# A DLRM tower on one core: layer 0 as four row slices by 128 pattern rows with squares from ScalarE, gathered rows transposed as they lie, and products cut into pieces of two tiles

## The chip, the core and the metric

One core of one Trainium2 chip runs the whole program. Its engines are TensorE (PE; its weight loads are listed apart as PEld), VectorE (DVE), ScalarE (ACT), GpSimd (POOL) and SyncE (SP), which here only issues transfers; sixteen DMA engines carry those between DRAM and the core's SBUF. Engines meet through semaphores. The metric is the device time of one launch in microseconds, as the median of several launches. All numbers are fp32.

## The reference

For each of 2048 samples, 32 ids pick one row of 16 numbers from each of 32 tables. Three layers of a compressed interaction follow, and a small dense tower ends it.

```
e  = stack([tbl_m[ids[:, m]] for m in range(32)], axis=1)          # (B, M, D) = (2048, 32, 16)
x0 = xk = e
for W in (W0, W1, W2):                                             # (32, 32, 64), (32, 64, 64), (32, 64, 64)
    xk = relu(einsum('bmd,bhd,mhk->bkd', x0, xk, W))
    outs.append(sum(xk, axis=2))                                   # over the 16 dims
h = concat(outs + [dense_ctx], axis=1)                             # 3 * 64 + 16 = 208
y = relu(relu(h @ W_top1 + b_top1) @ W_top2 + b_top2) @ W_top3
```

So each layer multiplies every field of `x0` by every field of its input, element by element, and sums the products with weights. In layer 0 both factors are `x0`: a product of fields a and b stands twice (with weights W0[a, b] and W0[b, a]), and a field times itself once.

## The kernel before

**Tiling.** The 2048 samples are 16 tiles of 128, and each tile is two steps: step s takes 8 of the 16 dims of tile s // 2, as 1024 columns (8 dims by 128 samples, in two chunks of 512). There are 32 steps. In one step, every layer's product is made for 128 partitions at a time: one "tile" of products is 128 partitions by 1024 columns, and TensorE multiplies it with a 128 by 64 block of weights, once for each chunk, into one of two PSUM banks `acc` (the two chunks fill its two halves of 64 partitions).

**The two factors.** One factor is a window of pattern rows. `rows_dram`, in DRAM, holds 136 rows per step, row r being field r % 8 + 8 * (r // 32 % 4) (`row_field`, L59); window t is rows t to t + 127, so that eight windows show every partition all the fields it needs. The windows are loaded into `rep_a` (windows 0 to 4, three buffers, in two transfers of 3 and 2 windows) and `rep_b` (windows 5 to 7, two buffers, one transfer). The other factor stands in PSUM or SBUF: in layer 0 the 32 fields four times over (`x0_ps`: the bank pair `tr`, or `s_ps` for step 1); in layers 1 and 2 the 64 rows of the layer's input twice over, once as they are (`x_ps`) and once with their halves of 32 rows swapped (`s_ps` for VectorE, `s_sb` in SBUF for GpSimd). Layer 0 needs 5 tiles, layers 1 and 2 need 16 each (8 of x, 8 of s).

**Who makes the products.** VectorE makes them into a ring of three slots of up to three tiles (L330); GpSimd makes four tiles of layer 1 and three of layer 2 straight into `pool_prod` (L291). The tables say which, and where TensorE takes GpSimd's:

```
L29  POOL_TILES = {1: (0, 4), 2: (5, 3)}
L30  POOL_SLOT = {1: 3, 2: 0}
L33  SLOTS = {0: (("c", 0, 3), ("c", 3, 2)),
L34           1: (("x", 0, 3), ("x", 3, 2), ("x", 5, 3), ("s", 4, 1), ("s", 5, 3)),
L35           2: (("x", 0, 3), ("x", 3, 2), ("x", 5, 3), ("s", 0, 3), ("s", 3, 2))}
```

**The order.** It is written out by hand and is the same on VectorE and TensorE: in iteration s of the main loop come layer 1 of step s, layer 0 of step s + 1, layer 2 of step s - 1 (`ORDER`, L42). VectorE also sums over dims: `z01` at L340 in every even iteration, `z2` at L347 in every fourth, each between the x and the s products of layer 1.

**The rows.** GpSimd gathers the embedding rows with one indirect DMA per table and tile (L270): 32 each for tiles 0 and 1 at the start, and then 16 in each iteration, behind the two products. ScalarE copies half of the dims of `emb`, in an order with dims outside and each field four times over, into `emb4` (`copy_emb`, L486), TensorE transposes that in eight pieces into `x0_ps` (L385), ScalarE copies the result to SBUF (`x0t`, L495), and SP stores it as rows, with four DMAs of 32 rows and one of 8 (L175, L176), waits for them (`rows_stored`), and loads `rep_a` of step s + 2 (L185). `rep_b` of step s + 1 is loaded (L189) as soon as VectorE is through with the x products of layer 2 of step s - 1, ahead of the store in SP's order.

**ScalarE** takes the sums out of `acc` with the relu (`keep_x`, L510), makes the swapped copy `s_sb` (`keep_s`, L522, four pieces of 32 partitions), shows both in PSUM (L531, L538), and spreads the results for the sums over dims (L546, L562).

The dense tower follows the last step; its weights and inputs lie in buffers that are free by then.

## Time and profile before

| | |
|---|---|
| median of 3 launches | 1289.43 us (1288.3 to 1289.97) |
| the profiled launch, its own time | 1288.96 us |
| its span in the trace | 1287.2 us |
| PE busy | 1135.4 us (88% of the span) |
| DVE busy | 1106.8 us (86%) |
| POOL busy | 987.1 us (77%) |
| ACT busy | 859.1 us (67%) |
| DMA | 162.96 MB, mean 127 GB/s |
| granted TensorE clock | 0.993 of full speed |

A profile has one execution. "Busy" leaves out the time in which an engine issues a DMA or handles a semaphore; GpSimd's gathers are counted, the gap between two of them is not. A row of the timeline has the start, the length, the engine, the line of the kernel, and in brackets how long the engine had been idle and what ended that.

### The profile page before, as it was taken

The numbers are of one execution on the slowest core, as the hardware profiler recorded it, in microseconds if no ns is written. First come the engines' busy times: TensorE is split into PE (matmuls) and PEld (weight loads), VectorE is DVE, ScalarE is ACT, GpSimd is POOL, SyncE is SP. The second block draws the span as 40 slices with busy tenths as digits, with TensorE's granted clock in tenths as the row PEclk, the third lists the DMA queues.
The fourth block names the chain that finished last, engine by engine and source line by source line (L and its number), as shares of the span: only waits on it lengthen the run. The fifth ranks groups of instructions, "written<-read, shape, count | busy, mean of one in ns | idle before, by whom it ended". The sixth has DMA issues, their size and how long they took to land.

```text
span 1287.2 us, 13650 instructions
## 1 busy us (share of the span) xinstructions
PE 1135.4 (88%) x5136; PEld 388.8 (30%) x5136; DVE 1106.8 (86%) x409; ACT 859.1 (67%) x861; POOL 987.1 (77%) x582
## 2 busy tenths in 40 slices
PE   0158999999999999999999999999999999999898
PEld 0012333333333333333333333333333333333243
DVE  0057999999999999999999999999999999999800
ACT  0145887777777778777777777778777777776342
POOL 7788888888888888888888888888888887444200
PEclk9989999999999999999999999999999999999999
DMA  2353443333334444433433344443333334333000
GB/s 49 104 203 103 154 153 131 114 136 143 140 112 155 154 153 154 153 120 108 146 144 123 135 152 154 155 155 128 114 136 143 136 115 153 150 150 104 27 7 0
DMA packets 44185, 162.96 MB, mean 127 GB/s; under 512 B 14580, under 2 KB 26612, under 8 KB 31816
## 3 DMA queue, kind: packets, MB, share of 16 engines
q1 hardware_dynamic: 27736, 157.87, 32.0%
q0 software_dynamic: 16384, 4.23, 3.0%
q8 instruction: 40, 0.66, 0.2%
q14 instruction: 25, 0.20, 0.0%
HBM read 142.64 MB, written 19.41 MB: 126 GB/s over the span
## 4 chain that ended last, share of the span: by engine, by line
POOL 31%; PE 26%; ACT 24%; issue 12%; DMA 3%; DVE 2%; SPq 1%; ACTq 0%; DVEq 0%; POOLq 0%
PE acc L391 21%; POOL pool_prod L291 19%; POOL emb L270 12%; ACT x_sb L510 9%; ACT s_sb L522 6%; ACT emb L486 4%; ACT x0t L495 2%; DMA rows_dram<-x0t 2%; ACT x_ps L531 2%; DVE slot L330 2%; PE s_ps L467 1%; DMA rep_a<-rows_dram 1%; SPq L175 1%; PE x_ps L467 1%; PE tr L467 1%
## 5 line engine op out<-in xcount | busy, mean ns | idle before, releaser
L391 PE MATMUL acc<-slot,w_sb 128*64 128x512 f32 x3840 | 856.5, 598 | 42.4 <-DVE slot L330 42.2
L270 POOL DMA_INDIRECT emb<-in_tbl,ids_sb x512 | 485.2, 948 | 152.8 <-issue 151.0
L391 PEld LDWEIGHTS acc<-slot,w_sb 128*64 128x64 f32 x3840 | 272.9, 138 | 593.3 <-issue 530.2
L330 DVE TENSOR_TENSOR slot<-x_ps,rep_a 128x3072 f32<-128x3072 f32 (+1 forms) x128 | 355.2, 2816 | 6.4 <-ACT x_ps L531 3.9
L291 POOL TENSOR_TENSOR pool_prod<-s_sb,rep_a 128x4096 f32<-128x4096 f32 x32 | 286.5, 8952 | 49.7 <-ACT s_sb L522 49.3
L522 ACT ACTIVATE s_sb<-x_sb 32x1024 f32<-32x1024 f32 x256 | 270.0, 1055 | 4.1
L510 ACT ACTIVATE x_sb<-acc 64x512 f32<-64x512 f32 x256 | 151.6, 592 | 169.0 <-PE acc L391 166.1
L330 DVE TENSOR_TENSOR slot<-s_ps,rep_a 128x3072 f32<-128x3072 f32 (+2 forms) x98 | 222.2, 2295 | 35.8 <-PE acc L391 16.4
L391 PE MATMUL acc<-pool_prod,w_sb 128*64 128x512 f32 x896 | 206.0, 599 | 53.1 <-POOL pool_prod L291 53.1
L330 DVE TENSOR_TENSOR slot<-tr,rep_a 128x3072 f32<-128x3072 f32 (+1 forms) x62 | 172.7, 2816 | 67.9 <-DMA rep_a<-rows_dram 56.9
L291 POOL TENSOR_TENSOR pool_prod<-s_sb,rep_b 128x3072 f32<-128x3072 f32 x32 | 216.5, 6765 | 14.4 <-ACT s_sb L522 14.4
L330 DVE TENSOR_TENSOR slot<-x_ps,rep_b 128x3072 f32<-128x3072 f32 x64 | 214.3, 3348 | 0.3 <-PE acc L391 0.3
L546 ACT ACTIVATE relu<-x_sb 64x1024 f32<-64x1024 f32 x64 | 127.2, 1987 | 18.5 <-DVE z L340 17.5
L538 ACT ACTIVATE s_ps<-s_sb 128x1024 f32<-128x1024 f32 x64 | 68.0, 1063 | 78.1 <-DVE slot L330 78.1
L391 PEld LDWEIGHTS acc<-pool_prod,w_sb 128*64 128x64 f32 x896 | 62.6, 138 | 190.6 <-issue 112.8
L330 DVE TENSOR_TENSOR slot<-s_ps,rep_b 128x3072 f32<-128x3072 f32 x32 | 107.1, 3348 | 2.0 <-PE acc L391 2.0
L531 ACT ACTIVATE x_ps<-x_sb 128x1024 f32<-128x1024 f32 x64 | 65.8, 1029 | 42.8 <-DVE slot L330 42.0
L486 ACT ACTIVATE emb<-emb 128x1024 f32<-128x1024 f32 x32 | 63.4, 1981 | 42.6 <-DMA emb<-in_tbl,ids_sb 41.9
L562 ACT ACTIVATE relu<-acc 64x512 f32<-64x512 f32 x64 | 67.9, 1060 | 21.7 <-PE acc L391 20.9
L385 PE MATMUL tr<-ident,emb 128*128 128x128 f32 x248 | 34.7, 284 | 47.9 <-ACT emb L486 47.9
L385 PEld LDWEIGHTS tr<-ident,emb 128*128 128x128 f32 x248 | 27.3, 143 | 72.2 <-issue 69.4
L340 DVE TENSOR_REDUCE z<-relu 128x128 f32<-128x2048 f32 x16 | 36.4, 2276 | 0.0
(40 smaller groups left out, 163.3 us busy)
## 6 DMA issues: line engine op xcount, KB each, us to landing
rep_a<-rows_dram SPq DMA_DIRECT2D x32, 1536.0 KB, 5.7
rep_b<-rows_dram SPq DMA_DIRECT2D x32, 1536.0 KB, 6.0
rep_a<-rows_dram SPq DMA_DIRECT2D x32, 1024.0 KB, 8.0
rows_dram<-x0t SPq DMA_DIRECT2D x128, 128.0 KB
emb<-in_tbl,ids_sb POOLq DMA_INDIRECT x512
w_sb<-in_W SPq DMA_DIRECT2D x2, 512.0 KB, 4.7
rows_dram<-x0t SPq DMA_DIRECT2D x32, 32.0 KB
z_dram<-z SPq DMA_DIRECT2D x16, 64.0 KB, 3.6
```

Source lines behind the costliest of these rows:

```text
L270: nc.gpsimd.indirect_dma_start(emb[i % 2][:, m, :], None, tables[m][:, :], bass.IndirectOffsetOnAxis(ap=ids_sb[:, i % IDS, m:m + 1], axis= ...
L291: nc.gpsimd.tensor_tensor(pool_prod[layer][:, :, :, :], s_sb[layer][:, :, :].unsqueeze(2).broadcast_to([P, 2, n, CH]), rep_tiles(s, t, n), ...
L330: nc.vector.tensor_tensor(slots[n % NSLOT][:, :, 0:width, :], x[:, :, :].unsqueeze(2).broadcast_to([P, 2, width, CH]), rep_tiles(s, t, wid ...
L385: last = nc.tensor.transpose(x0_ps[s][:, c, P * d:P * (d + 1)], of, ident[:, :])
L391: last = nc.tensor.matmul(bank[H * c:H * c + H, :], weight, moving[:, c, :], start=start, stop=stop)
L486: nc.scalar.activation(emb4[:, :, :, :], emb[i % 2][:, :, d:d + D // 2].rearrange("p m d -> p d m").unsqueeze(2) .broadcast_to([P, D // 2, ...
L510: last = nc.scalar.activation(x_sb[layer][H * half:H * half + H, c, :], bank[H * c:H * c + H, :], ACT.Relu)
L522: last = nc.scalar.activation(s_sb[layer][QUAD * quad:QUAD * (quad + 1), :, :], x_sb[layer][of:of + QUAD, :, :], ACT.Copy)
L531: nc.scalar.activation(x_ps[:, :, :], x_sb[layer][:, :, :], ACT.Copy).then_inc(x_ready[layer], 1)
L538: nc.scalar.activation(s_ps[:, :, :], s_sb[layer][:, :, :], ACT.Copy).then_inc(s_ready[layer], 1)
L546: nc.scalar.activation(relu01[H * layer:H * layer + H, :, d:d + 2 * DC].rearrange("k b d -> k d b"), x_sb[layer + 1][0:H, :, :].rearrange( ...
L562: last = nc.scalar.activation(relu2[H * half:H * half + H, :, d:d + DC].rearrange("k b d -> k d b"), bank[H * c:H * c + H, :].rearrange("k ...
```

## The change

Six edits, which hang together:

1. **Layer 0** is 4 windows instead of 5, and its other factor is new: `partner`, 128 rows that are read back from `rows_dram` so that partition p meets every pair of different fields within four windows (`partner_row`); host code gives each pair its weight W0[a, b] + W0[b, a] once and zero where it comes again. The 32 squares are made by ScalarE (`square`, from the first 32 partner rows, which are the 32 fields) and go to TensorE as a tile of 32 partitions ahead of the four others. `partner` has one SBUF buffer; ScalarE copies it to PSUM (`show_partner`) where VectorE reads it, as `x0_ps` was read.
2. **Transposes**: TensorE transposes `emb` as it was gathered, eight fields by 16 dims at a time, four pieces per tile (both steps at once) instead of eight per step. `copy_emb` and `emb4` go.
3. **`rows_dram`** has rows of 2048 columns (both steps of a tile). It is written once per tile, in iteration s even, by four DMAs of 128 partitions by 4 by 128 elements and one of 128 by 128. Windows and partner rows of one step are read as runs of 1024 elements.
4. **Partner rows**: seven DMAs per step (of 32, 8, 24, 16, 16, 24 and 8 rows), issued on SP ahead of the loads of `rep_a`; those of step 0 on ScalarE's queue. They wait until the partner rows of the step before are shown and squared.
5. **Pieces**: windows 0 to 3 are `rep_a`, 4 to 7 `rep_b`, each loaded in two transfers of two windows; VectorE makes two tiles at a time into a ring of four slots.
6. **GpSimd** makes two tiles of layer 1 and four of layer 2, six instead of seven. VectorE still makes 30: 4 + 14 + 12 instead of 5 + 12 + 13.

Tower weights move to other free buffers, and their two loads wait a little longer.

The core of the diff:

```
-A_TILES = 5
+A_TILES = 4
-A_GROUPS = ((0, 3), (3, 2))
+GROUPS = ((0, 2), (2, 2))
-POOL_TILES = {1: (0, 4), 2: (5, 3)}
-POOL_SLOT = {1: 3, 2: 0}
-SLOT_TILES = 3
-NSLOT = 3
+POOL_TILES = {1: (0, 2), 2: (4, 4)}
+POOL_SLOT = {1: 4, 2: 0}
+SLOT_TILES = 2
+NSLOT = 4
+TR_SLOT = {1: 5, 2: 2}
...
+PARTNER_BLOCKS = tuple((g, lo, hi, shift) for g in range(P // QUAD)
+                       for lo, hi, shift in ((0, g, 0), (g, P // QUAD, 1)) if lo < hi)
...
+        def partner_rows(s, lo, hi, shift):
+            return bass.AP(tensor=rows_dram.tensor,
+                           offset=(ROWS * (s // 2 % 2) + QUAD * lo + FB - shift) * TCOLS + COLS * (s % 2),
+                           ap=[[QUAD * TCOLS, hi - lo], [TCOLS, FB], [1, COLS]])
...
+                for n in range(QUAD // FB):
+                    sp.dma_start(bass.AP(tensor=rows_dram.tensor, offset=(ROWS * (i % 2) + FB * n) * TCOLS,
+                                         ap=[[P, P], [QUAD * TCOLS, M // FB], [1, P]]),
+                                 x0t[:, :, :]).then_inc(rows_stored, 16)
...
-                if s + 2 < STEPS:
-                    store_rows(s + 2)
+                if s % 2 == 0 and s + 2 < STEPS:
+                    store_rows(s // 2 + 1)
+                    sp.wait_ge(rows_stored, 16 * ROWS_DMAS * (s // 2 + 2))
                 if s + 2 < STEPS:
-                    sp.wait_ge(rows_stored, 16 * ROWS_DMAS * (s + 3))
-                    for g in range(len(A_GROUPS)):
+                    load_partner(s + 2)
+                    for g in range(len(GROUPS)):
...
+                if layer == 0:
+                    pe.wait_ge(squared, s + 1)
+                    pair_tile(bank, w0_own_sb[:, :], squares, True, False)
+                    first = False
...
+            def show_partner(s):
+
+                act.wait_ge(partner_in, 16 * len(PARTNER_BLOCKS) * (s + 1))
+                if s != 1:
+                    act.wait_ge(x0t_ready, s // 2 + 1)
+                if s >= 2:
+                    act.wait_ge(slot_full, slots_end(0, 0 if s == 2 else s - 1))
+                nc.scalar.activation(partner_ps[s][:, :, :], partner[:, :, :], ACT.Copy).then_inc(partner_shown, 1)
+
+            def square(s):
+
+                act.wait_ge(partner_in, 16 * len(PARTNER_BLOCKS) * (s + 1))
+                if s >= 1:
+                    act.wait_ge(slot_used, FIRST_SLOT[0, s - 1] + 1)
+                nc.scalar.activation(squares[:, :, :], partner[0:M, :, :], ACT.Square).then_inc(squared, 1)
...
                     keep_relu2(s - 2)
+                if s + 1 < STEPS:
+                    show_partner(s + 1)
+                    square(s + 1)
                 show_x(2, s - 1, (1, s) if s < STEPS else (2, s - 2))
...
-                if s + 2 < STEPS:
-                    copy_emb(s + 2)
...
-                if s + 2 < STEPS:
-                    take_x0(s + 2)
+                if s % 2 == 0 and s + 2 < STEPS:
+                    take_x0t(s // 2 + 1)
```

**SP's transfers, one iteration.** Before, in each iteration: the load of `rep_b`, five stores of rows, two loads of `rep_a`.

```order
L189 DMA rep_b<-rows_dram 128x3072 [waits pool_full2,slot_full]
L175 DMA rows_dram<-x0t 4x8x1024 [waits rep_b1_in,x0_ready,rep_a2_in1,rep_a2_in0]
L175 DMA rows_dram<-x0t 4x8x1024 x3
L176 DMA rows_dram<-x0t 8x1024
L185 DMA rep_a<-rows_dram 128x3072 [waits slot_full,rows_stored]
L185 DMA rep_a<-rows_dram 128x2048 [waits slot_full]
```

In the changed kernel, in an even iteration (an odd one has the same without the five rows of `rows_dram<-x0t`, and without the wait for `rows_stored`):

```order
L215 DMA rep_b<-rows_dram 128x2x1024 [waits pool_full2,slot_full]
L215 DMA rep_b<-rows_dram 128x2x1024
L196 DMA rows_dram<-x0t 128x4x128 [waits rep_a2_in0,partner_in,rep_b1_in0,rep_b0_in1,rep_a2_in1,rep_a1_in1,rep_b1_in1,rep_b0_in0,x0t_ready,rep_a1_in0]
L196 DMA rows_dram<-x0t 128x4x128 x3
L199 DMA rows_dram<-x0t 128x128
L224 DMA partner<-rows_dram 32x1x1024 [waits squared,partner_shown,rows_stored]
L224 DMA partner<-rows_dram 8x1024
L224 DMA partner<-rows_dram 24x1x1024
L224 DMA partner<-rows_dram 16x1x1024 x2
L224 DMA partner<-rows_dram 24x1x1024
L224 DMA partner<-rows_dram 8x1024
L210 DMA rep_a<-rows_dram 128x2x1024 [waits slot_full] x2
```

The seven partner transfers now stand between the stores and the loads of `rep_a`, and the loads of `rep_b` are two of two windows instead of one of three.

**VectorE, one iteration without a sum.** Before it is 12 products: layer 1 (x three, s two), layer 0 (`tr`, two), layer 2 (x three, s two).

```order
L330 TENSOR_TENSOR slot<-x_ps,rep_a 128x3072 [waits x_ready1,slot_used]
L330 TENSOR_TENSOR slot<-x_ps,rep_a 128x2x1024 [waits x_ready1,slot_used]
L330 TENSOR_TENSOR slot<-x_ps,rep_b 128x3072 [waits x_ready1,rep_b1_in,slot_used]
L330 TENSOR_TENSOR slot<-s_ps,rep_a 128x2x512 [waits s_ready1,slot_used]
L330 TENSOR_TENSOR slot<-s_ps,rep_b 128x3072 [waits s_ready1,slot_used]
L330 TENSOR_TENSOR slot<-tr,rep_a 128x3072 [waits rep_a1_in0,x0_ready,slot_used]
L330 TENSOR_TENSOR slot<-tr,rep_a 128x2x1024 [waits rep_a1_in1,x0_ready,slot_used]
L330 TENSOR_TENSOR slot<-x_ps,rep_a 128x3072 [waits x_ready2,slot_used]
L330 TENSOR_TENSOR slot<-x_ps,rep_a 128x2x1024 [waits x_ready2,slot_used]
L330 TENSOR_TENSOR slot<-x_ps,rep_b 128x3072 [waits x_ready2,slot_used]
L330 TENSOR_TENSOR slot<-s_ps,rep_a 128x3072 [waits s_ready2,slot_used]
L330 TENSOR_TENSOR slot<-s_ps,rep_a 128x2x1024 [waits s_ready2,slot_used]
```

In the changed kernel, the iteration after the one above, with its sum at the fifth place:

```order
L373 TENSOR_TENSOR slot<-x_ps,rep_a 128x2048 [waits x_ready1,slot_used] x2
L373 TENSOR_TENSOR slot<-x_ps,rep_b 128x2048 [waits x_ready1,rep_b0_in0,slot_used]
L373 TENSOR_TENSOR slot<-x_ps,rep_b 128x2048 [waits x_ready1,rep_b0_in1,slot_used]
L383 TENSOR_REDUCE z<-relu 128x128 [waits z01_stored,relu1_kept,relu0_kept]
L373 TENSOR_TENSOR slot<-s_ps,rep_a 128x2048 [waits s_ready1,slot_used]
L373 TENSOR_TENSOR slot<-s_ps,rep_b 128x2048 [waits s_ready1,slot_used] x2
L373 TENSOR_TENSOR slot<-tr,rep_a 128x2048 [waits rep_a1_in0,partner_shown,slot_used]
L373 TENSOR_TENSOR slot<-tr,rep_a 128x2048 [waits rep_a1_in1,partner_shown,slot_used]
L373 TENSOR_TENSOR slot<-x_ps,rep_a 128x2048 [waits x_ready2,slot_used] x2
L373 TENSOR_TENSOR slot<-x_ps,rep_b 128x2048 [waits x_ready2,slot_used] x2
L373 TENSOR_TENSOR slot<-s_ps,rep_a 128x2048 [waits s_ready2,slot_used] x2
```

Apart from the sum it is 15 products of two tiles, and the layer-0 products wait for `partner_shown` and a `rep_a` transfer, where they waited for `x0_ready` and a `rep_a` transfer.

**GpSimd, one iteration.** Before, the two products have 4096 and 3072 elements per partition, and 16 gathers follow.

```order
L291 TENSOR_TENSOR pool_prod<-s_sb,rep_b 128x3072 [waits pool_used2,s_kept2,rep_b1_in]
L270 DMA emb<-in_tbl,ids_sb 128x16 [waits emb_copied,ids_in3]
L270 DMA emb<-in_tbl,ids_sb 128x16 x15
L291 TENSOR_TENSOR pool_prod<-s_sb,rep_a 128x4096 [waits s_kept1,pool_used1,rep_a0_in1,rep_a0_in0]
L291 TENSOR_TENSOR pool_prod<-s_sb,rep_b 128x3072 [waits pool_used2,s_kept2,rep_b0_in]
```

In the changed kernel:

```order
L334 TENSOR_TENSOR pool_prod<-s_sb,rep_a 128x2048 [waits pool_used1,s_kept1,rep_a2_in0]
L334 TENSOR_TENSOR pool_prod<-s_sb,rep_b 128x4096 [waits s_kept2,pool_used2,rep_b1_in1,rep_b1_in0]
L313 DMA emb<-in_tbl,ids_sb 128x16 [waits transposed,ids_in3]
L313 DMA emb<-in_tbl,ids_sb 128x16 x15
L334 TENSOR_TENSOR pool_prod<-s_sb,rep_a 128x2048 [waits pool_used1,s_kept1,rep_a0_in0]
```

They now have 2048 and 4096 elements, and the gathers wait for the transposes of an earlier tile instead of ScalarE's copy.

## Rows read from the trace of the kernel before

**Rows 1.** Page, busy time: engine, us, share of the span, instructions.

```profile
PE 1135.4 (88%) x5136; PEld 388.8 (30%) x5136; DVE 1106.8 (86%) x409; ACT 859.1 (67%) x861; POOL 987.1 (77%) x582
```

**Rows 2.** Timeline of GpSimd: start, length (us), line, operands, and [idle before].

```profile
82.43 8.92 POOL L291 TENSOR_TENSOR pool_prod<-s_sb,rep_a 128x4096 f32<-128x4096 f32 x1
...
111.25 8.89 POOL L291 TENSOR_TENSOR pool_prod<-s_sb,rep_a 128x4096 f32<-128x4096 f32 x1
...
1071.63 8.97 POOL L291 TENSOR_TENSOR pool_prod<-s_sb,rep_a 128x4096 f32<-128x4096 f32 x1
...
1099.14 8.97 POOL L291 TENSOR_TENSOR pool_prod<-s_sb,rep_a 128x4096 f32<-128x4096 f32 x1 [11.84 <-ACT s_sb L522]
```

**Rows 3.** Waits of the whole run: who for whom, us in total, times, longest.

```profile
POOL pool_prod L291 <- ACT s_sb L522: 63.7, 4, 19.3
...
PE acc L391 <- POOL pool_prod L291: 53.1, 28, 5.1
```

**Rows 4.** Groups of instructions on GpSimd: count, busy us, mean ns, idle before.

```profile
L270 POOL DMA_INDIRECT emb<-in_tbl,ids_sb x512 | 485.2, 948 | 152.8 <-issue 151.0 <-DMA ids_sb<-in_ids 1.2 <-ACT s_sb L522 0.6
L291 POOL TENSOR_TENSOR pool_prod<-s_sb,rep_a 128x4096 f32<-128x4096 f32 x32 | 286.5, 8952 | 49.7 <-ACT s_sb L522 49.3
L291 POOL TENSOR_TENSOR pool_prod<-s_sb,rep_b 128x3072 f32<-128x3072 f32 x32 | 216.5, 6765 | 14.4 <-ACT s_sb L522 14.4
```

**Rows 5.** Timeline of VectorE near the end, after the last gather.

```profile
1111.43 2.28 DVE L347 TENSOR_REDUCE z<-relu 128x128 f32<-128x2048 f32 x1
1113.62 1.21 DVE L330 TENSOR_TENSOR slot<-s_ps,rep_a 128x1024 f32<-128x1024 f32 x1
1114.75 3.35 DVE L330 TENSOR_TENSOR slot<-s_ps,rep_b 128x3072 f32<-128x3072 f32 x1
1118.01 5.54 DVE L330 TENSOR_TENSOR slot<-tr,rep_a 128x3072 f32<-128x3072 f32 x2
...
1132.20 5.54 DVE L330 TENSOR_TENSOR slot<-s_ps,rep_a 128x3072 f32<-128x3072 f32 x2
1137.67 5.54 DVE L330 TENSOR_TENSOR slot<-x_ps,rep_a 128x3072 f32<-128x3072 f32 x2
...
1172.63 5.54 DVE L330 TENSOR_TENSOR slot<-x_ps,rep_a 128x3072 f32<-128x3072 f32 x2
```

**Rows 6.** Timeline of TensorE in one iteration: eight transposes, sixty matmuls in a row.

```profile
634.65 1.09 PE L385 MATMUL tr<-ident,emb 128*128 128x128 f32 x8
635.67 13.10 PE L391 MATMUL acc<-slot,w_sb 128*64 128x512 f32 x60
```

**Rows 7.** Groups on ScalarE, columns as in rows 4.

```profile
L522 ACT ACTIVATE s_sb<-x_sb 32x1024 f32<-32x1024 f32 x256 | 270.0, 1055 | 4.1
...
L538 ACT ACTIVATE s_ps<-s_sb 128x1024 f32<-128x1024 f32 x64 | 68.0, 1063 | 78.1 <-DVE slot L330 78.1
...
L486 ACT ACTIVATE emb<-emb 128x1024 f32<-128x1024 f32 x32 | 63.4, 1981 | 42.6 <-DMA emb<-in_tbl,ids_sb 41.9
L495 ACT ACTIVATE x0t<-tr 128x1024 f32<-128x1024 f32 x31 | 31.8, 1025 | 2.9 <-PE tr L385 2.1
```

**Rows 8.** Timeline of SP's queue near the end: load of `rep_b`, stores, load of `rep_a`.

```profile
1132.31 0.32 SPq L189 DMA_DIRECT2D rep_b<-rows_dram  x1
1133.88 2.61 SPq L175 DMA_DIRECT2D rows_dram<-x0t  x4
...
1144.11 0.80 SPq L185 DMA_DIRECT2D rep_a<-rows_dram  x2
```

**Rows 9.** Page, DMA issues: count, KB of one, median us from issue to landing.

```profile
rep_a<-rows_dram SPq DMA_DIRECT2D x32, 1536.0 KB, 5.7
```

**Rows 10.** Busy time by stretch; the last two columns: share of 16 DMA engines, GB/s.

```profile
604.50:609.50 5.00, 5.00 (x26) 1.65 (x24) 5.00 (x3) 4.95 (x5) 4.07 (x5) 1.00 0.35 102
612.00:618.00 6.00, 3.97 (x18) 0.92 (x14) 6.00 (x4) 3.34 (x4) 6.00 (x1) 1.00 0.96 402
1205.20:1205.30 0.10, 0.10 (x2) 0.00 (x0) 0.00 (x0) 0.10 (x1) 0.00 (x0) 1.00 0.55 164
```

More of the change, by code:

```diff
@@ L79, in cin @@
         emb = [sb(f"emb{q}", [P, M, D]) for q in range(2)]
-        emb4 = sb("emb4", [P, D // 2, P // M, M])
-        x0t = sb("x0t", [P, COLS])
+        x0t = sb("x0t", [P, M // FB, P])
+        partner = sb("partner", [P, 2, CH])
+        squares = sb("squares", [M, 2, CH])
         rep_a = [sb(f"rep_a{n}", [P, A_TILES, COLS]) for n in range(NA)]
@@ L112, in cin @@
         tr = ps("tr", [P, 2, CH])
-        x0_ps = [s_ps if s == 1 else tr for s in range(STEPS)]
+        partner_ps = [s_ps if s == 1 else tr for s in range(STEPS)]
         mlp_banks = [bank[:, c, :] for bank in (tr, x_ps, s_ps) for c in range(2)]
@@ L565, in keep_relu2 @@
                 last.then_inc(relu2_kept, 1)
-            copy_emb(0)
-            take_x0(0)
-            copy_emb(1)
-            take_x0(1)
+            take_x0t(0)
+            act.wait_ge(rows_stored, 16 * ROWS_DMAS)
+            for g, lo, hi, shift in PARTNER_BLOCKS:
+                act.dma_start(partner[QUAD * g + FB * lo:QUAD * g + FB * hi, :, :].rearrange("p c n -> p (c n)"),
+                              partner_rows(0, lo, hi, shift)).then_inc(partner_in, 16)
+            show_partner(0)
+            square(0)
+            show_partner(1)
+            square(1)
             keep_x(1, 0)
@@ L576, in _ @@
             keep_x(1, 1)
-            copy_emb(2)
             keep_s(1, 1)
-            take_x0(2)
+            take_x0t(1)
             show_x(1, 1, (1, 0))
@@ L633 @@
     window = row_field(np.arange(P)[:, None] + np.arange(WIN)[None, :])
-    own = np.broadcast_to(np.arange(P)[:, None] % M, window.shape)
+    mine = row_field(partner_row(np.arange(P)))
+    first, both = {}, np.zeros((P, A_TILES, 2), np.int64)
+    zero = np.concatenate([w0.reshape(M * M, H), np.zeros((1, H), w0.dtype)])
+    for t in range(A_TILES):
+        for p in range(P):
+            a, b = int(mine[p]), int(window[p, t])
+            seen = first.setdefault((min(a, b), max(a, b)), (p, t)) != (p, t)
+            both[p, t] = (M * M, M * M) if seen else (M * a + b, M * b + a)
     as_is = np.broadcast_to(np.arange(P)[:, None] % H, window.shape)
@@ L643 @@
         **{k: np.ascontiguousarray(inputs[k]) for k in ("W_top1", "b_top1", "W_top2", "b_top2", "W_top3")},
[L644 to L645 removed]
+        "w0_pair": np.ascontiguousarray(zero[both[:, :, 0]]),
+        "w0_swap": np.ascontiguousarray(zero[both[:, :, 1]]),
+        "w0_own": np.ascontiguousarray(w0[mine[0:M], mine[0:M]]),
         "W1": np.ascontiguousarray(np.asarray(inputs["L0_rec_W1"])[windows, of]),
```

168 lines of the change are left out of this document (88 added, 80 removed).

## The prediction

> **What bounds the kernel now.** I read the page first, then the timeline of each engine, then the waits. The page names no bound: four engines are busy 67% to 88% of the span [rows 1]. GpSimd's figure, 77%, misleads, because the gap between two gathers isn't counted: 151.0 us over 512 gathers is 0.295 us each, so one gather takes 0.948 + 0.295 = 1.24 us [rows 4]. An iteration has 16 of them (19.9 us) and two products (8.95 + 6.77 us), 35.6 us together. That is the pace of the kernel: the layer-1 product starts at 111.25 and, 27 iterations later, at 1071.63, or 35.57 us apart, with no idle time; the first bracket comes at 1099.14, when the gathers have ended [rows 2]. GpSimd waited for its input only four times, while TensorE waited 28 times for GpSimd [rows 3]. So **GpSimd sets the pace** from the start to 1071.63.
>
> What comes next shows after the gathers: VectorE's iteration from 1137.67 to 1172.63 is 34.96 us without a bracket, one sum of 2.19 us (1111.43 to 1113.62) in it [rows 5]. So VectorE is at most 0.6 us behind GpSimd.
>
> **The change part by part**, by the steady iteration first.
>
> *GpSimd.* A tile costs 8.952 - 6.765 = 2.19 us [rows 4]. One tile fewer: 35.57 - 2.19 = 33.38 us.
>
> *VectorE.* From start to start, one tile takes 1.13 us and three take 3.26 [rows 5]: 1.065 a tile and 0.065 an instruction. Thirty tiles stay; 15 products of two, at 2.20, are 33.0 us, against 34.96 - 2.19 = 32.77 before. The sums (16 and 8 in 32 iterations) add 0.75 x 2.19 = 1.64. VectorE's mean iteration becomes **34.64 us**: GpSimd falls behind it by 1.26, and the most to be had is 35.57 - 34.64 = 0.93 us an iteration.
>
> *TensorE.* Sixty matmuls are fifteen tiles in 13.10 us [rows 6], 0.873 a tile. It had 37 tiles and eight transposes (1.09 us); it has 37 tiles, if I count the squares as a full one, and two transposes on average: 32.3 + 0.3 = 32.6 us. A matmul over 32 partitions isn't in the trace; between nothing and 0.873 us, I take the latter. Either way TensorE stays under VectorE, so the transposes saved (0.8 us) are worth nothing by themselves. Its lag matters to the ring: VectorE's next-to-last layer-2 product needs the slot of that layer's first, which TensorE frees 1.3 us ahead, by adding up 0.873s after the four GpSimd tiles. No stall, but a thin cover.
>
> *ScalarE.* 859.1 / 32 = 26.8 us [rows 1]. It loses `copy_emb` (1.98) and `take_x0` (1.03), and gains `show_partner` (1.06, as L538), a square (1.06, as the 32-partition copy at L522) and half of a half-size copy to `x0t` (0.26) [rows 7]: 26.2 us. The new wait in `show_partner` holds back, on ScalarE, layer 2's `x_ps` and the next `keep_x`. But VectorE needs that `x_ps` only after layer 0's products, which wait for the same partner rows, so the wait is paid once.
>
> *The way through `rows_dram`* is the part that the trace of before doesn't show whole. Rows of two steps are stored in the even iteration, and the partner rows stand between that store and the loads of `rep_a`. I take as zero VectorE's end of the layer-2 x products in an even iteration, which releases SP. Before, with GpSimd out of the way, it went so: zero at 1132.20, load of `rep_b` at 1132.31, stores at 1133.88, and at 1144.11 the store was known and `rep_a` was issued: 11.9 us [rows 5, 8]. In that, 1.57 MB of load at 402 GB/s is 3.9 us, and 0.56 MB of stores, at the 102 GB/s that stores reach alone, 5.5 [rows 10]; 2.5 is left for starting and landing. Elsewhere a load of 1.57 MB lands after 5.7 us [rows 9], which leaves 1.8.
> - First hop now: `rep_b` is 2.10 MB, 5.2 us. The stores are 1.11 MB in runs of 512 bytes over all partitions. Bounds: 2.8 us at 402 GB/s, 10.9 at 102. I take 3.7, because the store of `z` has the same runs and moved 164 GB/s on 0.55 of the engines [rows 10], 298 on all. With 2.1 for starting and landing: 11.0 us.
> - Second hop: seven partner transfers and two loads on SP's queue. The stores before, four groups of eight rows in each, moved 102 GB/s on 0.35 of the engines, gathers included [rows 10]: about four engines, one for each group. Partner transfers have 4, 3, 2, 2 and 3 groups, and two are eight single rows. If each begins with the first engine, that one carries 5 x 8 + 2 = 42 rows of 4 KB, at 402 / 0.96 / 16 = 26.2 GB/s 6.6 us; spread evenly the 0.52 MB would take 1.3. I take 6.6, since the store's row is the nearest shape. The two loads behind it are 131 KB on that engine, 5.0 us. With 1.8: 13.4 us.
>
> The last window of `rep_a` lands at **24.4 us**. VectorE wants it after two layer-2 s products (4.4), seven of layer 1 (15.4) and one of layer 0 (2.2): at 22.0 us, or 24.2 in the odd iterations that have a sum. So VectorE waits 2.4 us in one odd iteration and 0.2 in the next, 2.6 in four: 0.65 an iteration. The steady pace is 34.64 + 0.65 = **35.29 us**, 0.28 less than now.
>
> The Trainium skill has a rule for that second hop ("DMA: Bandwidth & Descriptors", section "Why a DMA increments its semaphore by 16 and not by 1"): a transfer issued from SP runs on the largest number of engines, up to 16, that divides the slowest dimension of both sides, and on the lowest-numbered ones. It speaks against this change: the partner transfers would get 4, 8, 3, 2, 2, 3 and 8 engines, with the first two in all of them. The trace agrees for the stores (4 by 8 rows, 0.35 of the engines); for a dimension of 3 or 2 no row shows it. By the rule the chain is 24.4 us; without it 19.1, and VectorE would never wait.
>
> *Start.* GpSimd makes its first product at 82.43, after 64 gathers, and its second at 111.25 [rows 2]. The first now takes 8.95 - 2 x 2.19 = 4.58 us, 4.4 less; I give back 2 us because its input hangs on two partner copies that come one after the other: 2.4 gained at the second product. Two iterations run at GpSimd's 33.38 before VectorE is the later: 4.4. Together 6.8 (4 to 9).
>
> *End.* Iterations without gathers were already VectorE's and stay so. Layer 2 of the last step has 13.2 us of products instead of 14.2: 1.0 gained. The tower weights' later loads hide behind that layer.
>
> *Sum.* 6.8 + 25 x 0.28 + 1.0 = 14.8 us. The profiled launch took 1288.96 us for a span of 1287.2, and the median is 1289.43, 0.47 above: 1289.4 - 14.8 = **1275 us**. Each microsecond on the chain is 0.5 an iteration, or 12.5 us on the total.
>
> **The rivals.**
> - *The rows come in time*: the chain is 22 us or less, because the partner copy is spread or the stores drain faster. Then 34.64 us an iteration: 6.8 + 23.3 + 1.0 = 31 us, **1258 us**. For it: DMA is far from full (0.35 to 0.96 of the engines in bursts). Against it: the row of the stores, with a quarter of the engines.
> - *The rows come too late*, and the wait for `rep_a` and `partner` takes the place of GpSimd's. Where the chain is over 25.0 us, the waits of four iterations pass 4 x 0.93 us and the pace is slower than now; over 25.6, the total is, the 7.8 us of start and end being used up. A price: stores in runs of 512 bytes at half of the rate that the `z` row shows (7.4 instead of 3.7) make 28.1 us, waits of 6.1 and 3.9 us, 37.1 an iteration, and 25 x 1.57 - 7.8 = 31 us more: **1321 us**. For it: 1.11 MB in short runs is 17 times the store that the rate is from, and the queue is shared with 2.10 MB of loads right ahead. Against it: fewer steps wait for a store, one in two.
> - *Nothing moves*: the wait for rows is as long as GpSimd's was, chain of 25.4 to 25.8 us, **1287 to 1292 us**. This is also what comes out if GpSimd's pace doesn't fall, because its products wait for ScalarE instead; against that, GpSimd started its last products only when `s_sb` came (11.84 us idle at 1099.14), and VectorE still ran without a bracket [rows 2, 5].
>
> **How the numbers follow.** The forecast, a chain that binds a little (22 to 25.4 us), gets 0.42; rows in time 0.22; rows too late 0.28; nothing moves 0.08. Within 0.2%, or 2.6 us, is about what a measurement of this kernel can tell from no change. Faster is the first two, 0.64; same 0.08; slower 0.28. The range goes from 1254 (rows in time, start at its best) to 1308: a chain of 27.1 us, which leaves out the slower half of the too-late case and of the faster cases only what lies under 1254, together 0.2.
>
> **What would show it.** In the profile after: GpSimd's layer-1 products with brackets that name ScalarE, and busy time down by 32 x 2.19 = 70 us. VectorE without brackets in even iterations, and in every second odd one some 2.4 us ahead of the layer-0 products, put down to DMA (`rep_a` or, by way of ScalarE, `partner`). From the load of `rep_b` to that of `rep_a` about 15 us on SP in even iterations. Partner transfers at a few engines' share. The prediction is wrong in kind if VectorE waits for TensorE (the ring), if even iterations show the wait as well, or if GpSimd still runs without a bracket; wrong in size if the chain isn't 24 to 25 us.

## The result, and where the time went

The changed kernel takes **1365.1 us** (1361.9 to 1368.8), against 1288.9 us for the kernel before in the same runs: a ratio of **1.059**, 95% interval 1.057 to 1.062. The forecast was 1275 us, faster, with 1308 as the upper end. It is slower by 76 us, and what happened is the rival "the rows come too late", priced there at 1321.

The page of the changed kernel, busy time of each engine, and its groups for layer 0's products (DVE L373), for the copy of the partner rows (ACT L538) and for GpSimd's small product:

```profile
PE 1168.0 (86%) x4944; PEld 360.2 (26%) x4944; DVE 1113.7 (82%) x505; ACT 829.8 (61%) x877; POOL 918.7 (67%) x582
...
L373 DVE TENSOR_TENSOR slot<-tr,rep_a 128x2048 f32<-128x2048 f32 x62 | 141.3, 2288 | 157.4 <-DMA rep_a<-rows_dram 93.8
L334 POOL TENSOR_TENSOR pool_prod<-s_sb,rep_a 128x2048 f32<-128x2048 f32 x32 | 146.3, 4572 | 159.2 <-issue 83.8
...
L538 ACT ACTIVATE tr<-partner 128x1024 f32<-128x1024 f32 x31 | 31.9, 1028 | 314.9 <-DMA partner<-rows_dram 314.9
```

GpSimd's busy time fell from 987.1 to 918.7 us [rows 1], by 68.4. The work was taken off it as the forecast said, and no engine is more than 86% busy: something else is waited for. The waits name it (who for whom, us in total, times, longest):

```profile
POOL pool_prod L334 <- ACT s_sb L571: 128.8, 32, 23.4
...
DVE slot L373 <- DMA rep_a<-rows_dram: 106.2, 42, 11.9
...
DVE slot L373 <- PE acc L431: 4.4, 7, 1.5
```

GpSimd, which waited for `s_sb` four times before [rows 3], now waits for it 32 times; from 257 us on, no iteration is without a wait of it. VectorE waits for the windows of `rep_a` 42 times. One such stretch, by the timeline (start, length, operands, idle before): SP's queue, then ScalarE's copy of the partner rows, then VectorE's layer-0 products.

```profile
634.37 0.87 SPq L215 DMA_DIRECT2D rep_b<-rows_dram  x2
635.73 5.26 SPq L196 DMA_DIRECT2D rows_dram<-x0t  x4
641.04 3.00 SPq L199 DMA_DIRECT2D rows_dram<-x0t  x1
647.17 4.45 SPq L224 DMA_DIRECT2D partner<-rows_dram  x7
651.67 0.90 SPq L210 DMA_DIRECT2D rep_a<-rows_dram  x2
...
660.10 1.03 ACT L538 ACTIVATE tr<-partner 128x1024 f32<-128x1024 f32 x1 [14.05 <-DMA partner<-rows_dram]
...
662.66 2.29 DVE L373 TENSOR_TENSOR slot<-tr,rep_a 128x2048 f32<-128x2048 f32 x1 [8.54 <-DMA rep_a<-rows_dram]
665.22 2.29 DVE L373 TENSOR_TENSOR slot<-tr,rep_a 128x2048 f32<-128x2048 f32 x1 [0.26 <-DMA rep_a<-rows_dram]
```

This is the prediction's chain. With its zero at 634.3, SP is past the store 12.9 us later (11.0 forecast), ScalarE shows the partner rows 12.9 us after the first of their transfers (the longest of fourteen; the table has the mean), and the second window is in VectorE's hands at 31.0 us (24.4 forecast).

For the whole run I take the time from one load of `rep_b` (L215) to the next: SP issues it when VectorE has ended the layer-2 x products, so it marks VectorE's pace. "With store" is an interval that begins in an even iteration, where the changed kernel has its store, the mean of 14; "other" is the mean of the 15 between them. After VectorE's last layer-0 product begins, 11.0 us of its work are left to the next mark (one product of layer 0 and four of layer 2, at 2.20), so a mean chain can be read as the interval less 11.0, wherever VectorE waits for it. The last two columns are means over the same 14 intervals, counted from the marked load. One of e1's four launches took 2822.6 us and is counted as slow; its ratio is that of the other three (1266.4 to 1268.3).

| kernel | time, us | ratio to before [95%] | interval with store / other | zero to first partner issue | partner issue to its copy |
|---|---|---|---|---|---|
| changed | 1365.1 | 1.059 [1.057, 1.062] | 40.43 / 36.08 | 12.89 | 11.28 |
| e1 no partner reads | 1268.0 | 0.983 [0.981, 0.985] | 34.49 / 35.28 | - | - |
| e7 one transfer | 1272.8 | 0.987 [0.985, 0.990] | 35.53 / 35.32 | 12.75 | 4.25 |
| e3 store early | 1295.9 | 1.005 [1.003, 1.007] | 35.59 / 36.07 | 1.02 | 18.28 |
| e4 long runs | 1355.8 | 1.051 [1.049, 1.053] | 40.53 / 35.33 | 12.19 | 12.18 |
| e2 eight rows | 1326.0 | 1.029 [1.027, 1.031] | 39.03 / 35.19 | 12.99 | 7.35 |
| e11 rep_a first | 1407.1 | 1.092 [1.090, 1.094] | 43.23 / 35.98 | 13.78 | 15.03 |
| e10 odd early | 1366.9 | 1.061 [1.059, 1.063] | 41.12 / 35.18 | 12.83 | 11.72 |
| e5 partner early | 1265.5 | 0.982 [0.980, 0.983] | 34.22 / 35.30 | off the chain | off the chain |
| e8 partner early, eight rows | 1257.9 | 0.976 [0.974, 0.977] | 34.13 / 35.19 | off the chain | off the chain |
| e9 and the start split | 1258.5 | 0.977 [0.975, 0.978] | 34.07 / 35.31 | off the chain | off the chain |

The 76.3 us between the two spans divide as follows. The first marked load of an iteration is at 139.62 (before: 137.55), 2.1 later; the last at 1246.83 (1167.28), so 29 intervals take 1107.2 us instead of 1029.7, **77.5 more**; from there to the end it is 116.7 instead of 119.9, 3.2 less. The time was lost in the pace.

### The profile page after: what moved, and what is told of

It reads as the page before. It is cut to its first block, busy times and chain, and to the rows that moved or that the text cites. A ratio compares the mean times of both kernels' runs of the same rounds, so it can differ in the third digit from the quotient of the medians.

```text
span 1363.5 us, 13664 instructions
## 1 busy us (share of the span) xinstructions
PE 1168.0 (86%) x4944; PEld 360.2 (26%) x4944; DVE 1113.7 (82%) x505; ACT 829.8 (61%) x877; POOL 918.7 (67%) x582
## 4 chain that ended last, share of the span: by engine, by line
DMA 33%; DVE 21%; PE 17%; issue 11%; SPq 9%; ACT 5%; POOL 2%; ACTq 0%; DVEq 0%
DMA rep_a<-rows_dram 20%; DVE slot L373 19%; PE acc L431 13%; DMA rep_b<-rows_dram 8%; SPq L224 5%; DMA rows_dram<-x0t 4%; SPq L196 3%; ACT s_sb L571 2%; POOL emb L313 2%; DVE z L383 1%; PE s_ps L510 1%; DMA partner<-rows_dram 1%; SPq L215 1%; ACT x_sb L559 1%; ACT relu L595 1%
## 5 line engine op out<-in xcount | busy, mean ns | idle before, releaser
L431 PE MATMUL acc<-slot,w_sb 128*64 128x512 f32 x3840 | 902.7, 617 | 59.1 <-DVE slot L373 58.7
L334 POOL TENSOR_TENSOR pool_prod<-s_sb,rep_b 128x4096 f32<-128x4096 f32 x32 | 286.6, 8957 | 53.6 <-ACT s_sb L571 53.6
L373 DVE TENSOR_TENSOR slot<-x_ps,rep_a 128x2048 f32<-128x2048 f32 x128 | 286.5, 2279 | 5.0 <-ACT x_ps L580 5.0
L373 DVE TENSOR_TENSOR slot<-x_ps,rep_b 128x2048 f32<-128x2048 f32 x128 | 286.6, 2278 | 1.5 <-PE acc L431 1.5
L373 DVE TENSOR_TENSOR slot<-tr,rep_a 128x2048 f32<-128x2048 f32 x62 | 141.3, 2288 | 157.4 <-DMA rep_a<-rows_dram 93.8
L334 POOL TENSOR_TENSOR pool_prod<-s_sb,rep_a 128x2048 f32<-128x2048 f32 x32 | 146.3, 4572 | 159.2 <-issue 83.8
L373 DVE TENSOR_TENSOR slot<-s_ps,rep_a 128x2048 f32<-128x2048 f32 x98 | 220.8, 2279 | 17.9 <-DMA rep_a<-rows_dram 12.4
L538 ACT ACTIVATE tr<-partner 128x1024 f32<-128x1024 f32 x31 | 31.9, 1028 | 314.9 <-DMA partner<-rows_dram 314.9
L373 DVE TENSOR_TENSOR slot<-s_ps,rep_b 128x2048 f32<-128x2048 f32 x64 | 143.2, 2277 | 0.0
L431 PE MATMUL acc<-squares,w_own_sb 32*64 32x512 f32 x128 | 42.7, 746 | 80.7 <-ACT squares L545 80.7
```

Source lines behind the costliest of these rows:

```text
L334: nc.gpsimd.tensor_tensor(pool_prod[layer][:, :, :, :], s_sb[layer][:, :, :].unsqueeze(2).broadcast_to([P, 2, n, CH]), rep_tiles(s, t, n), ...
L373: nc.vector.tensor_tensor(slots[n % NSLOT][:, :, 0:width, :], x[:, :, :].unsqueeze(2).broadcast_to([P, 2, width, CH]), rep_tiles(s, t, wid ...
L431: last = nc.tensor.matmul(bank[H * c:H * c + H, :], weight, moving[:, c, :], start=start, stop=stop)
```

## The experiments

**Theory:** store, partner rows and `rep_a` stand one behind the other and set the pace; the forecasts for the engines' own work are right. **Rivals:** the engines don't reach their forecast pace (the ring, the clock, more products); short runs make the loads slow; or the store alone is to blame.

### e1: no partner reads

```
-                for g, lo, hi, shift in PARTNER_BLOCKS:
+                for g, lo, hi, shift in PARTNER_BLOCKS if s < 2 else ():
```

(and the waits on `partner_in` stop counting at two steps)

> Leaves out the partner reads of steps 2 to 31: partner keeps the rows of step 1, ScalarE still shows and squares it in every step, the store, rep_a and rep_b stay. Theory (the pace is set by the way through rows_dram: store, partner, rep_a): the window loads of rep_a follow the store directly, some 10 us earlier, and VectorE's wait on rep_a of 106 us falls to under 15; the pace falls from 39.4 us to VectorE's own work, about 34.7, and the time to 1225 to 1275 us. Rival (the products over two tiles, the two acc banks and the four slots, or the granted clock hold the pace by themselves): 1330 us or more, with the idle time of VectorE moved to slot_used or the x and s tiles.

Measured: 1268.0 us, 34.49 / 35.28 us an interval. VectorE waited 15.7 us for `rep_a` in the whole run, 11.0 of it once at the start:

```profile
DVE slot L373 <- DMA rep_a<-rows_dram: 15.7, 7, 11.0
```

So the pace without these reads is 34.9 us on average, some small waits included, and the forecast of 34.64 for VectorE's own work was right within 0.3. The rival of ring, clock and products is out.

### e7: the same bytes in one transfer

```
-PARTNER_BLOCKS = tuple((g, lo, hi, shift) for g in range(P // QUAD) ...)
+PARTNER_BLOCKS = ((0, 0, P // FB, 0),)
...
-                           ap=[[QUAD * TCOLS, hi - lo], [TCOLS, FB], [1, COLS]])
+                           ap=[[TCOLS, P], [1, COLS]])
```

> The seven partner transfers of a step become one transfer of 128 rows (window 0 itself, so other rows than the kernel needs, but the same 128 runs of 4 KB), spread over all engines and issued once. Theory with the partner's few engines as its main cause: the partner rows land about 4 us after the issue instead of 12.9, rep_a's issue comes 4 us earlier too, the second hop falls from 18 us to about 8 to 10, VectorE's wait on rep_a to under 25 us, the time to 1225 to 1285 us. Rival (4-KB runs read slowly from DRAM wherever they come from, or the store in the chain is the main cause): the second hop stays at 14 us or more and the time above 1320 us.

Measured: 1272.8 us. The first hop is what it was (12.75), but the partner rows are shown 4.25 us after their issue, not 11.28. The stretches of busy time show why (last two columns: share of 16 DMA engines, GB/s). With seven transfers, from the second microsecond after the issue:

```profile
649.00:653.00 4.00, 4.00 (x22) 1.36 (x20) 4.00 (x3) 0.00 (x0) 3.23 (x4) 1.00 0.32 75
```

and in e7, with one:

```profile
676.00:678.00 2.00, 2.00 (x12) 0.71 (x10) 2.00 (x2) 0.00 (x0) 1.87 (x1) 1.00 0.96 363
```

Five engines' worth, gathers included, against all of them. Beside which rows they are, nothing differs in this pair but how 128 rows of 4 KB are cut into transfers, and so how many are issued; it is worth 92 us on the total, 10.7 of them before the first marked load (128.95 instead of 139.62) and 80 in the pace.

The Trainium skill's rule that the prediction cites ("DMA: Bandwidth & Descriptors", section "Why a DMA increments its semaphore by 16 and not by 1") gives 16 engines to a tile of 128 partitions and 2 to 8, always the lowest-numbered, to the blocks of 8 to 32 rows. The trace agrees as far as it goes: 0.96 of sixteen for the one transfer and 0.32, other traffic included, for the seven together; which engines they are, no row shows.

### e3: the store early

```
+                if s % 2 == 0 and s >= 2 and s + 2 < STEPS:
+                    store_rows(s // 2 + 1)
                 if s % 2 == 0 and s >= 2:
                     store_z01(s // 2 - 1)
...
-                    layer_of(2, s - 1, s // 2 + 1 if s % 2 == 0 and s + 2 < STEPS else None)
+                    layer_of(2, s - 1)
```

(TensorE's transposes go to layer 1 of the same iteration, ScalarE's copy to `x0t` ahead of `show_partner`)

> Transposes, x0t and the store of the next tile are moved from the end of an even iteration to its start, nothing else: the store no longer stands between the loads of rep_b and of partner. Theory (store, partner and rep_a in one row): the even iterations' chain loses the 5 to 7 us of the store, as long as in the odd ones; the odd iterations' waits of 4 to 9 us on rep_a fall by about that, and the time is 1290 to 1325 us: better by 40 to 75 us, but not all of it, since partner and rep_a still follow rep_b at 18 us. Rival (the store is hidden behind rep_b's landing and isn't in the chain): within 15 us of 1365.

Measured: 1295.9 us, 69 us better, as expected. It is not all of it: the partner rows now queue right behind `rep_b`'s 2.10 MB and are shown 18.28 us after their issue:

```profile
606.20 0.88 SPq L215 DMA_DIRECT2D rep_b<-rows_dram  x2
607.19 5.42 SPq L224 DMA_DIRECT2D partner<-rows_dram  x7
612.65 1.09 SPq L210 DMA_DIRECT2D rep_a<-rows_dram  x2
...
625.38 1.03 ACT L541 ACTIVATE tr<-partner 128x1024 f32<-128x1024 f32 x1 [8.71 <-DMA partner<-rows_dram]
...
628.00 2.29 DVE L376 TENSOR_TENSOR slot<-tr,rep_a 128x2048 f32<-128x2048 f32 x1 [2.05 <-DMA rep_a<-rows_dram]
630.56 2.29 DVE L376 TENSOR_TENSOR slot<-tr,rep_a 128x2048 f32<-128x2048 f32 x1 [0.28 <-DMA rep_a<-rows_dram]
```

Moving the store (69), and taking out the few engines (92) or the partner rows altogether (97), each gives about the whole loss of 76 or more: the gains don't add, since below 22 to 24 us the chain costs nothing.

### e4: longer runs

```
-                               offset=(ROWS * (s // 2 % 2) + t) * TCOLS + COLS * (s % 2),
-                               ap=[[TCOLS, P], [TCOLS, n], [1, COLS]])
+                               offset=(ROWS * (s % 4) + t) * COLS,
+                               ap=[[COLS, P], [1, n * COLS]])
```

(`partner_rows` likewise: rows of `COLS` elements, one behind the other)

> The loads of rep_a, rep_b and partner read rows of 4 KB that lie one behind the other (a window of two tiles is one run of 8 KB) instead of rows of 4 KB with another step's 4 KB between them; the store is unchanged, so the data are other rows than the kernel needs, the same bytes from the same 1.11 MB. Theory with the halved runs as a cause of slow reads: rep_b's 2.10 MB fall from about 7.6 us to about 5.2, rep_a's 1.05 MB by 1 to 1.5 us, the wait on rep_a by a third to a half, the time to 1295 to 1335 us. Rival (runs and their distance don't matter, the few engines of partner do): within 15 us of 1365.

Measured: 1355.8 us, 9 us better, so the rival was nearer. The loads of `rep_b` did become faster, a median of 6.7 us to landing instead of 8.6, and the first hop shorter by 0.7; the other intervals are now without a wait (35.33). But the intervals with the store stayed at 40.5: the partner rows are shown 0.9 us later after their issue, which takes the 0.7 back. Run length is a small cause.

### e2: sixteen transfers of eight rows

```
-PARTNER_BLOCKS = tuple((g, lo, hi, shift) for g in range(P // QUAD) ...)
+PARTNER_BLOCKS = tuple((g, i, i + 1, int(i >= g)) for g in range(P // QUAD) for i in range(P // QUAD))
```

> The 128 rows of partner in 16 transfers of 8 rows instead of 7 of 8 to 32 rows; nothing else. The engine with the most rows has then 16 instead of 42, but SyncE issues 16 transfers at about 0.65 us instead of 7, and rep_a is issued behind them. Theory (rows in a row on the first engines set the landing): partner lands with its last issue, 16 x 0.65 + about 2.5 = 13 us after the first, no sooner than now (12.9), but with the engines free, rep_a follows 3 us behind its own issue at 11: the second hop falls from 18 to about 16 us, 1325 to 1350 us. Rival (the few engines aren't the cause, the number of issues counts): the hop grows by 5 us and the time goes above 1380.

Measured: 1326.0 us. The rows are shown 7.35 us after the first issue, 3.9 sooner than with seven transfers and far sooner than I had expected (13): an issue takes 0.34 us, not 0.65 (first row; the second is an odd iteration, right behind `rep_b`, at 0.49).

```profile
702.66 5.36 SPq L223 DMA_DIRECT2D partner<-rows_dram  x16
...
729.22 7.86 SPq L223 DMA_DIRECT2D partner<-rows_dram  x16
```

Only 1.4 us of the 3.9 reach the interval (39.03): `rep_a` is now the later one, and behind sixteen issues its loads go out 18.49 us after the zero instead of 17.46. Nine issues more cost about a microsecond, and the smaller load of the first engine, 16 rows for 42 by the prediction's count, is worth more than that.

### e11: rep_a ahead of partner

```
-                    load_partner(s + 2)
+                    if s % 2 == 1:
+                        load_partner(s + 2)
                     for g in range(len(GROUPS)):
                         ...
                         load_a(s + 2, g)
+                    if s % 2 == 0:
+                        load_partner(s + 2)
```

> In even iterations the two loads of rep_a are issued ahead of partner's seven transfers, not behind them; nothing else. It tells what makes partner land 12.9 us after its first issue there, where alone on the queue (odd iterations of the run with the early partner) it is through after 10. If the rows on the first engine take that time by themselves, partner is issued 0.9 us later, waits for rep_a on those engines too, and is shown 13 to 16 us after the store: the time is 1355 to 1400 us. If rep_a's packets, issued 4.5 us behind partner's first, get in between partner's rows and hold them up, they are now through before most of partner has been issued, partner is shown about 11 us after the store, and VectorE's waits fall by 2 to 3.5 us in each odd iteration: 1315 to 1345 us.

Measured: 1407.1 us, 7 above the upper end of the first expectation and far from the second; the partner rows take 15.03 us from their issue. So putting `rep_a` behind them isn't what makes them late: behind `rep_a` they come later still. How long they take with the queue to themselves, e5 shows, where seven transfers are issued at 679.46 and no other load is near:

```profile
679.00:688.00 9.00, 7.74 (x34) 1.84 (x32) 9.00 (x5) 2.20 (x4) 6.87 (x8) 1.00 0.37 67
688.00:690.00 2.00, 2.00 (x12) 0.66 (x10) 2.00 (x2) 1.21 (x3) 1.53 (x2) 1.00 0.19 36
```

About 10 us for 0.52 MB (after 690 only gathers are left, at 8 GB/s). The rest of the mean of 11.28 is the way from the last row to the copy, and what `rep_a`, issued behind, adds; the two weren't separated.

### e10: odd iterations alone

```
+                if s % 2 == 1 and s + 2 < STEPS:
+                    load_partner(s + 2)
                 if s >= 1:
                     sp.wait_ge(slot_full, x_slots_end(2, s - 1))
...
-                    load_partner(s + 2)
+                    if s % 2 == 0:
+                        load_partner(s + 2)
```

> In odd iterations alone SyncE issues partner's seven transfers ahead of rep_b, as soon as the step before has been shown; even iterations keep the row store, partner, rep_a. The store isn't touched. Theory (the row with the store in it, 31 us long, sets the pace, the row without it costs little: 0 to 1.6 us of VectorE's wait in the iteration behind): those small waits go, the waits of 4 to 9 us stay, the pace falls from 38.2 us to between 37 and 38, 1335 to 1360 us. Rival (both rows set it alike, or one late row pushes the next): below 1320 us.

Measured: 1366.9 us, no gain; a miss. The other intervals fell as expected, from 36.08 to 35.18, but those with the store rose from 40.43 to 41.12. In this run the partner rows of the next step are issued as soon as the last are shown, when the windows of `rep_a` still land; whether that is what lengthens the chain wasn't separated. Of VectorE's waits for rows only those in the intervals with the store are left, 6.86 us in each on average, and the time is what it was: that chain sets the pace without the other.

### e5, e8, e9: off the path

e5 is e3, and in it SP issues the partner rows ahead of the wait for VectorE's x products:

```
+                if s + 2 < STEPS:
+                    load_partner(s + 2)
                 if s >= 1:
                     sp.wait_ge(slot_full, x_slots_end(2, s - 1))
                     sp.wait_ge(pool_full[2], s)
                     load_b(s + 1)
...
-                    load_partner(s + 2)
                     for g in range(len(GROUPS)):
```

> The early store, and besides it SyncE issues partner's seven transfers as soon as the step before has been shown and squared, ahead of rep_b, not behind it: only rep_b and rep_a are left behind VectorE's release. The transfers are as slow as ever. Theory (it is the row store, partner, rep_a behind one release that sets the pace): VectorE's own work of 35.2 us with a sum and 33 without one, mean 34.6, as in the run without partner reads; the wait on rep_a under 15 us after the start; 1262 to 1275 us, and so faster than the kernel before by 1 to 2 per cent. Rival (the slow transfers hurt wherever they lie, since they occupy the first engines that rep_b and rep_a need too): the pace stays at 35.5 us or more, 1285 us or more.

Measured: **1265.5 us**. The transfers are as slow as ever, and it doesn't matter. e8 is e5 with e2's sixteen transfers:

> As the run with the early store and the early partner, with partner in 16 transfers of 8 rows as well. Theory: the pace stays VectorE's 34.6 us, since partner is off the path; a difference comes from the start alone, where partner of steps 0 and 1 stands in the way: from 8 us earlier (the first engine has 16 rows instead of 42) to 2 us later (16 issues). 1258 to 1277 us. Rival (few engines hurt rep_a and rep_b too): a shorter pace than that of the run before it in this job, by 0.3 us or more an iteration.

Measured: **1257.9 us**, 2.4% faster than the kernel before. Its page, and VectorE's waits in the whole run:

```profile
PE 1134.0 (90%) x4944; PEld 354.4 (28%) x4944; DVE 1109.0 (88%) x505; ACT 834.1 (66%) x877; POOL 919.1 (73%) x582
```

```profile
DVE slot L376 <- ACT tr L541: 60.9, 1, 60.9
DVE slot L376 <- DMA rep_a<-rows_dram: 10.9, 3, 10.3
```

All of these lie in the start; from 125 us on VectorE doesn't wait for rows. An iteration of it, with `rep_b` loads at 620.31 and 655.47, 35.16 apart:

```profile
620.31 0.90 SPq L214 DMA_DIRECT2D rep_b<-rows_dram  x2
622.51 2.56 SPq L209 DMA_DIRECT2D rep_a<-rows_dram  x2
632.43 2.59 SPq L195 DMA_DIRECT2D rows_dram<-x0t  x4
635.06 1.90 SPq L198 DMA_DIRECT2D rows_dram<-x0t  x1
637.01 0.45 SPq L230 DMA_DIRECT2D z_dram<-z  x1
639.72 5.49 SPq L223 DMA_DIRECT2D partner<-rows_dram  x16
655.47 0.90 SPq L214 DMA_DIRECT2D rep_b<-rows_dram  x2
```

Store and partner rows now move in the 33 us between `rep_a` and the next `rep_b`.

e9 is e8 with the start's sixteen transfers of steps 0 and 1 issued half by SP and half by ScalarE, and `rep_a` of step 1 ahead of step 1's.

```
+            load_a(0, 0)
+            load_partner(0, 1)
+            load_a(0, 1)
             for g in range(len(GROUPS)):
                 load_a(1, g)
+            load_partner(1, 1)
...
```

> As the run before it in this job, and at the start the 16 transfers of steps 0 and 1 are issued half by ScalarE and half by SyncE, with rep_a of step 1 ahead of partner of step 1. If the start is late because partner of steps 0 and 1 come one behind the other, each 13 to 16 us long, the first iterations come 5 to 10 us earlier and the time is 1250 to 1268 us; if it is late because of the rows' transfer as such (the gathers of tile 1 running beside it), within 3 us of the run before it.

Measured: 1258.5 us, within 0.6 us of e8, so the second expectation is the nearer. The first products begin 2.4 us earlier (64.89 instead of 67.31) and the first marked load 2.7 us, where the first expectation had 5 to 10. In the profiled pair the intervals give back 0.8 of it, and what is left, 2 us, is within the spread of the launches (1256.3 to 1259.6 for e8). No gain is shown.

## Why the prediction was wrong, step by step

- **The engines' own work: right.** GpSimd's busy time fell by 68.4 us (70 forecast). VectorE's iteration without a wait is 35.16 us with a sum and 33.0 without (35.19 and 33.0 forecast), as e8 shows; over its 29 intervals the mean is 34.68 (34.64). With the rows in time the kernel takes 1258 us, the price of the first rival, to the microsecond; that the start was worse there and the end better makes this partly luck.
- **How the chain turns into time: right.** Waits were forecast as the chain less 22.0, or 24.2 with a sum. The mean interval with the store, 40.43, is a chain of 29.4, and by that rule half of 7.4 and 5.2, 6.3 us; VectorE's idle time there is 6.17 on average.
- **The first hop was mis-sized by 1.9 us:** 11.0 forecast, 12.89 measured. The prediction's doubt was the stores' runs of 512 bytes. They are the smaller part. By the stretches:

```profile
634.00:636.00 2.00, 2.00 (x12) 0.91 (x12) 2.00 (x2) 1.23 (x3) 1.57 (x1) 1.00 0.20 51
636.00:638.00 2.00, 2.00 (x14) 0.58 (x10) 2.00 (x2) 1.96 (x3) 2.00 (x1) 1.00 0.90 248
638.00:640.00 2.00, 2.00 (x12) 0.71 (x10) 2.00 (x2) 1.98 (x3) 1.00 (x1) 1.00 1.02 342
640.00:642.00 2.00, 2.00 (x12) 0.72 (x10) 2.00 (x2) 1.98 (x2) 0.80 (x1) 1.00 0.88 225
642.00:644.00 2.00, 2.00 (x13) 0.57 (x9) 2.00 (x2) 1.98 (x3) 2.00 (x1) 1.00 1.06 366
644.00:647.00 3.00, 3.00 (x16) 0.77 (x12) 3.00 (x2) 2.04 (x2) 3.00 (x1) 1.00 0.84 250
```

  the engines are full from 636, and 0.10 + 0.50 + 0.68 + 0.45 + 0.73 + 0.75 = 3.2 MB went in the 12 us from 635: `rep_b`'s 2.10 and the stores' 1.11. The last five microseconds, in which the stores are, run at 250 to 366 GB/s. By the packets in the trace, the stores' (512 bytes each) go from 642.28 to 646.82, 4.5 us where 3.7 were forecast, and `rep_b`'s (4096 bytes) from 635.37 to 643.59, 8.2 us where 5.2 were. The first six, which are mostly `rep_b`, run at 225 to 342, where the forecast took 402 from a stretch of the kernel before [rows 10], whose loads have runs of 8 and 12 KB. e4's longer runs gave back 0.7 of the 1.9; what makes the rest isn't separated.
- **The second hop is the step that failed: the price of a partner row.** 1.8 + 6.6 = 8.4 us forecast, 11.28 measured. The kind was right (few engines carry the rows), the price was not: 42 rows of 4 KB on one engine were priced at 26.2 GB/s, 0.156 us a row, 6.6 us. e5 shows the rows with the queue to themselves. In the 22 steps in which no other load runs beside them, a row, which is one packet of 4096 bytes in the trace, takes 0.202 us on average; their 128 packets lie within 8.35 us, and the last ends 9.8 us after the first issue. 42 packets of 0.202 us in a row are 8.5 us, so the count of 42 fits and the price per row doesn't. The trace of the kernel before could have given it: packets of 4096 bytes, most of them the stores', take 0.187 us on average there, and the 26.2 GB/s were taken from loads in runs of 8 and 12 KB. The 2.9 us of error are 36 us of time at the prediction's own rate of 12.5 for each; its range left the chain only 2.7 us on the upper side (24.4 to 27.1), although this price came from one row of another shape.
- **`rep_a` behind it:** 29.4 - 12.89 - 11.28 = 5.2 us; 5.0 forecast. That the two agree is partly luck, since the same price stood in it. An estimate: at 0.202 us the 42 partner rows and the 32 rows of `rep_a` on the first engine are 14.9 us, with 1.8 for starting and landing 16.7; from the first partner issue on, 16.5 were measured and 13.4 forecast. The whole chain is 29.4 instead of 24.4, and 1.9 + 2.9 are 4.8 of the 5.0.
- **Even iterations:** said to be free of waits, and named as what would make the forecast wrong in kind. VectorE's layer-0 products there wait 0.44 us on average, since the partner rows queue behind `rep_b` and are shown 18.4 us after their issue. I had counted a chain only where there is a store. The interval in which it falls is 36.08 instead of 35.16. Beside the 0.44 it has 0.29 of waits for TensorE, 4.4 us in the whole run, which the prediction had named as a sign too; in e10, where the partner rows of these iterations come early, the interval is 35.18 and both are gone. That is 0.9 x 15 = 13.5 us; the intervals with the store (40.43 against 24.4 + 11.0 = 35.4) are 5.0 x 14 = 70 us. Together 84 of the 90 us by which the forecast missed.
- **The start:** 6.8 us forecast as gained, with 2 us given back for two partner copies, one after the other. These copies set the start: in the changed kernel the first comes 15.9 us after its issue and the second 13.0, and GpSimd's second product stands at 117.43 instead of 108.8 (111.25 before, [rows 2]). The first marked load is 2.1 us later than before, and in e7, with one transfer for seven, it is 10.7 us earlier than in the changed kernel. This term had the wrong sign.

```profile
52.17 5.18 ACTq L619 DMA_DIRECT2D partner<-rows_dram  x7
68.10 1.03 ACT L538 ACTIVATE tr<-partner 128x1024 f32<-128x1024 f32 x1 [22.37 <-DMA partner<-rows_dram]
...
83.17 1.03 ACT L538 ACTIVATE s_ps<-partner 128x1024 f32<-128x1024 f32 x1 [13.07 <-DMA partner<-rows_dram]
```

- **The rival that came true** had the right mechanism and the wrong cause: it made the stores slow. It took 28.1 us of chain for 1321; the measured 29.4 gives 1337 by its own formula, and the even iterations and the start make up the rest.

## What to carry to other kernels

Before work is cut into transfers by row blocks, ask on how many DMA engines each block runs: the same 0.52 MB took 4.3 us as one transfer over 128 partitions, 7.4 as sixteen of 8 rows and 11.3 as seven of 8 to 32 rows. When a step is inserted in a chain that ends near its deadline, look first for an earlier place in the queue, where its slowness is free: that gave 100 us here, for the store and the partner rows together, and making the step quicker in its place gave 39 (e2; e7's 92 came with other rows than the kernel needs). Price a row by rows of the same length: 4 KB took an engine 0.202 us here, not the 0.156 that longer runs gave. And a forecast within two or three microseconds of a threshold, at 12.5 us of time for each, has its error on one side only; the range has to follow.
